# Head outputs transposed by identity products on 64 rows and projected by one product per tile, with the sequence norms, the units and the last group in another order

## What was changed

The transposed head outputs are laid out with the two images of a tile side by side in the columns and both halves of the features in the 128 rows, so that one product of 128 rows by 128 columns projects a tile. Until now the two halves were added up in PSUM by four products of 64 rows by 64 columns. The four transposes of a group become sixteen products with a 64-row identity. The output weights are loaded as [128, 128] instead of twice.

Apart from that, calls stand in another order: the reading of the third set of sequence norms moves from the attention of group 3 into that of group 4; the copy of the low half of the transposed keys stands ahead of the sums of routing rows; and in the last groups, the second norm of group 7, the choice of experts, the routing and the units are placed anew among the chunks, with two more key copies ahead of the last table of experts.

```diff
-            for b in range(2):
-                sp.dma_start(wp2[L * b:L * b + L, :, :], w_out).then_inc(S["ld_attn"], 16)
+            for k in range(2):
+                sp.dma_start(wp[L * k:L * k + L, :], w_out[:, k, :]).then_inc(S["ld_attn"], 16)
...
 # TensorE, t_ot
-                    mm = pe.transpose(banks[bank_of(g)][:, P * t:P * t + P],
-                                      o_sb[:, g % 2, t].rearrange("p b j d -> p (b j d)"), ident[:, :])
+                    for b in range(2):
+                        for k in range(2):
+                            r = slice(L * k, L * k + L)
+                            mm = pe.matmul(banks[bank_of(g)][r, P * t + L * b:P * t + L * b + L],
+                                           o_sb[r, g % 2, t, b].rearrange("p j d -> p (j d)"), ident[r, r],
+                                           start=True, stop=True)
...
 # TensorE, t_y
-                    for k in range(2):
-                        for b in range(2):
-                            r = slice(L * b, L * b + L)
-                            c = P * t + L * k
-                            mm = pe.matmul(banks[bank_of(g)][r, D * t:D * t + D], oT[r, 0, c:c + L], wp2[r, k, :],
-                                           start=(k == 0), stop=(k == 1))
+                    mm = pe.matmul(banks[bank_of(g)][:, D * t:D * t + D], oT[:, 0, P * t:P * t + P], wp[:, :],
+                                   start=True, stop=True)
...
 # VectorE, loop over groups (d_route is split into d_slots and d_rows)
+                if g == 4:
+                    seq_norms_out(2)
                 if nxt:
                     d_cx(g + 1)
                 d_o(g, 0)
...
                 d_o(g, 1)
-                if g == 3:
-                    seq_norms_out(2)
                 if g == 1:
                     ln1_stats(GROUPS - 1)
+                if g >= 2:
+                    d_slots(g - 2)
+                if nxt:
+                    d_bT(g + 1)
+                if g >= 2:
+                    d_rows(g - 2)
                 if g - 3 in LAST:
                     d_chosen(LAST.index(g - 3))
-                if g >= 2:
-                    d_route(g - 2)
-                if nxt:
-                    d_bT(g + 1)
...
 # VectorE, last groups
             d_ln2(G)
+            key_copy(4)
+            d_ln2_apply(G)
             d_top(G - 1)
-            d_ln2_apply(G)
-            key_copy(4)
-            d_route(G - 1)
             key_copy(5)
...
 # ScalarE, last groups
             f_xT(3)
             store_chunk(0)
+            e_sel(G - 1)
             f_h(2)
             f_y(1)
-            e_sel(G - 1)
+            e_rstd2(G)
             f_xT(4)
             store_chunk(1)
-            e_rstd2(G)
...
 # TensorE, last groups
             f_tp(3)
+            t_l(G - 1)
             f_m1(2)
             f_m2(1)
-            t_l(G - 1)
             f_tp(4)
             f_m1(3)
             f_m2(2)
             t_x2(G)
-            t_route(G - 1)
             f_tp(5)
-            t_l(G)
             f_m1(4)
             f_m2(3)
...
+            t_l(G)
             f_tp(6)
             f_m1(5)
             f_m2(4)
+            t_route(G - 1)
...
```

More of the change, by code:

```diff
@@ L124, in vit_tower_kernel @@
         wqv = sb("wqv", [P, 2 * D])
-        wp2 = sb("wp2", [P, 2, D])
+        wp = sb("wp", [P, D])
         selT = sb("selT", [P, E])
@@ L654, in _ @@
             store_chunk(2)
+            f_h(4)
+            f_y(3)
             e_sel(G)
-            for n in range(4, CHUNKS):
+            f_xT(6)
+            store_chunk(3)
+            for n in range(5, CHUNKS):
                 f_h(n)
@@ L931, in d_route, with d_slots @@
             def d_route(g):
+                d_slots(g)
+                d_rows(g)
+            def d_slots(g):
                 ts = slice(GT * g, GT * g + GT)
@@ L940, in d_route, with d_rows @@
                                   ALU.mult).then_inc(S["route_read"], 1)
+            def d_rows(g):
+                ts = slice(GT * g, GT * g + GT)
                 dve.wait_ge(S["route_read"], g + 1)
@@ L1023, in _ @@
             d_cx(0)
+            gate_out(GROUPS - 2)
+            d_cc(0)
             gate_inner(GROUPS - 1)
-            d_cc(0)
-            gate_out(GROUPS - 2)
             d_bT(0)
@@ L1095, in _ @@
             d_route(G - 2)
+            if G - 2 in LAST:
+                d_counts(LAST.index(G - 2))
             key_copy(2)
@@ L1098, in _ @@
             d_ln2(G)
+            key_copy(4)
+            d_ln2_apply(G)
             d_top(G - 1)
-            d_ln2_apply(G)
-            key_copy(4)
-            d_route(G - 1)
             key_copy(5)
             if G - 2 in LAST:
-                d_units(LAST.index(G - 2))
+                d_begun(LAST.index(G - 2))
+                d_chosen(LAST.index(G - 2))
             d_top(G)
+            key_copy(6)
+            d_route(G - 1)
+            key_copy(7)
             if G - 2 in LAST:
                 d_etab(LAST.index(G - 2))
-            key_copy(6)
-            if G - 1 in LAST:
-                d_units(LAST.index(G - 1))
             d_route(G)
-            key_copy(7)
+            key_copy(8)
             d_units(BLOCKS - 1)
-            if G - 1 in LAST:
-                d_etab(LAST.index(G - 1))
-            key_copy(8)
+            key_copy(9)
+            key_copy(10)
             d_etab(BLOCKS - 1)
-            for n in range(9, CHUNKS):
+            for n in range(11, CHUNKS):
                 key_copy(n)
-                if n - 9 in range(BLOCKS):
-                    d_pos_y(n - 9)
+                if n - 11 in range(BLOCKS):
+                    d_pos_y(n - 11)
                 if n in combine_after:
@@ L1224, in t_bt @@
                 if g == 4:
+                    pe.wait_ge(S["bm_s"], 4 * 2 + 1)
+                if g == 5:
                     pe.wait_ge(S["bm_dve"], 3)
@@ L1369, in t_bm @@
                 pe.wait_ge(S["bm_s"], 4 * (i + 1))
+                if i == 2:
+                    pe.wait_ge(S["xT_copied"], NORM_GROUPS[i] + 1)
                 pe.transpose(banks[bank][:, c + P:c + P + n], seqmax_b[0:n, :], ident[0:n, 0:n])\
@@ L1389, in _ @@
             t_n2(1)
+            embed(GROUPS - 2)
             t_bt(0, 0)
             t_bt(0, 1)
-            embed(GROUPS - 2)
             for g in range(GROUPS - 1):
@@ L1399, in _ @@
                 t_s(g, 0)
+                if g - 4 in LAST:
+                    t_row(LAST.index(g - 4))
                 if g == 0:
@@ L1413, in _ @@
                     t_a2(g + 1)
+                    if g == 4:
+                        t_bm(2)
                     t_at(g + 1, 0)
@@ L1421, in _ @@
                     t_at(g + 1, 1)
-                if g == 3:
-                    t_bm(2)
                 if old:
@@ L1428, in _ @@
                     t_bt(g + 1, 1)
-                if g - 3 in LAST:
-                    t_row(LAST.index(g - 3))
             def f_tp(n):
@@ L1479, in _ @@
             t_s(G, 0)
+            if G - 4 in LAST:
+                t_row(LAST.index(G - 4))
             t_y(G - 1)
@@ L1501, in _ @@
             t_x2(G)
-            t_route(G - 1)
             f_tp(5)
-            t_l(G)
             f_m1(4)
             f_m2(3)
-            if G - 2 in LAST:
-                t_row(LAST.index(G - 2))
+            t_l(G)
             f_tp(6)
@@ L1511, in _ @@
             f_m2(4)
+            t_route(G - 1)
+            if G - 2 in LAST:
+                t_row(LAST.index(G - 2))
             f_tp(7)
-            if G - 1 in LAST:
-                t_row(LAST.index(G - 1))
-            t_route(G)
             f_m1(6)
             f_m2(5)
+            t_route(G)
             f_tp(8)
@@ L1520, in _ @@
             f_m2(6)
+            f_tp(9)
+            f_m1(8)
+            f_m2(7)
             t_row(BLOCKS - 1)
-            for n in range(8, CHUNKS):
+            for n in range(9, CHUNKS):
                 if n + 1 < CHUNKS:
```

## The computation

```python
h = patches_to_tokens(x)                       # tanh(softplus) gate, W3, position code
# attention within each image, 8 heads of 16, queries = keys, negative squared distances as scores
xn = layernorm(h); qk, v = split(xn @ W_qkv)
scale = 1 / (norm_of_all_q * max_over_image(norm(xn)) + 1e-10)
attn = softmax(100 * score(qk, qk) * scale)
out = (attn @ v).transpose(0, 2, 1, 3).reshape(b, t, dim)
h = h + out @ W_proj + b_proj
# experts: each token to the two with the largest sigmoid(xn @ expert_sel.T)
xn = layernorm(h)
h = h + sum over the two experts e of w[e] * (relu(xn @ keys[e]) @ values[e])
```

## Where the time went without the edit

| | |
|---|---|
| measured time, median of 3 | 302.37 us |
| profiled execution, its own time | 301.66 us |
| its span in the trace | 299.8 us |
| TensorE matmuls busy | 249.4 us (83%) |
| VectorE busy | 194.3 us (65%) |
| ScalarE busy | 179.6 us (60%) |
| GpSimd busy | 150.8 us (50%) |
| mean granted TensorE clock | 0.926 |
| chain that ended last: TensorE | 60% of the span |
| chain that ended last: VectorE | 13% of the span |
| GpSimd's gathers waiting for stored chunks (y_rows) | 18.9 us in 2 waits, the longest 15.8 us |

### Profiler output for the unedited kernel

One profiled execution on the slowest core, in us unless ns is written; L12 is line 12 of the kernel. 1 busy time (PEld: TensorE's weight loads), 2 busy tenths in 40 slices (PEclk: granted clock), 3 DMA queues, 4 the chain that ended last, 5 costly groups with the idle time before them and its releaser, 6 DMA issues.

```text
span 299.8 us, 9332 instructions
## 1 busy us (share of the span) xinstructions
PE 249.4 (83%) x3173; PEld 212.6 (71%) x3173; DVE 194.3 (65%) x833; ACT 179.6 (60%) x379; POOL 150.8 (50%) x165
## 2 busy tenths in 40 slices
PE   7999997999999799989899799899999888850000
PEld 3455566888898688868799798799999877840000
DVE  3668898579797939898986777862354635532220
ACT  2379988777878467856545535667777665630000
POOL 5604420021127472747476477501777567777760
PEclk9999999999999879999999869999999999995555
DMA  6999996000001010104445457867999989873230
GB/s 162 347 386 401 331 297 185 2 3 2 4 10 57 21 55 11 58 18 129 120 130 155 145 147 233 258 185 206 268 267 269 279 231 271 244 215 101 61 104 10
DMA packets 69789, 47.81 MB, mean 159 GB/s; under 512 B 6384, under 2 KB 65392, under 8 KB 69488
## 3 DMA queue, kind: packets, MB, share of 16 engines
q1 hardware_dynamic: 44528, 28.35, 31.4%
q10 hardware_dynamic: 21120, 10.49, 12.0%
q0 software_dynamic: 4096, 8.40, 9.6%
HBM read 24.14 MB, written 23.07 MB: 157 GB/s over the span
## 4 chain that ended last, share of the span: by engine, by line
PE 60%; DVE 13%; issue 6%; POOL 5%; DMA 5%; ACT 5%; SPq 3%; POOLq 0%; DVEq 0%; ACTq 0%
PE bank L1453 10%; PE bank L1472 9%; PE bank L1139 9%; PE bank L1295 6%; POOL arena_a L369 5%; PE bank L1255 5%; PE bank L1441 4%; PE bank L1193 4%; PE bank L1157 2%; PE bank L1152 2%; PE bank L1269 2%; SPq L277 2%; DMA arena_a<-y_rows,pos_y 2%; DMA y_rows<-yb 2%; PE bank L1178 2%
## 5 line engine op out<-in xcount | busy, mean ns | idle before, releaser
L363 POOL DMA_INDIRECT xg_rows<-xn,pos_u x64 | 62.2, 972 | 49.0 <-DVE pos_u L944 31.9
L369 POOL DMA_INDIRECT arena_a<-y_rows,pos_y x64 | 60.8, 950 | 37.9 <-DMA y_rows<-yb 18.9
L1453 PE MATMUL bank<-arena_a,arena_b 128*128 128x128 f32 x320 | 44.1, 282 | 4.6 <-ACT arena_a L606 2.9
L1472 PE MATMUL bank<-values_sb,arena_b 128*128 x320 | 43.5, 280 | 0.9 <-ACT yb L620 0.9
L1453 PEld LDWEIGHTS bank<-arena_a,arena_b 128*128 128x128 f32 x320 | 39.7, 195 | 6.3 <-ACT arena_a L606 3.5
L1472 PEld LDWEIGHTS bank<-values_sb,arena_b 128*128 128x128 f32 x320 | 39.8, 195 | 1.2 <-issue 1.1
L1082 DVE SCALAR_TENSOR_TENSOR h<-arena_a,topw,h 128x128 f32<-128x128 f32 x32 | 11.3, 352 | 42.4 <-DMA arena_a<-y_rows,pos_y 42.4
L1001 DVE COPY arena_b<-keys_sb 128x128 f32 x160 | 26.9, 241 | 15.6 <-issue 9.2
L613 ACT ACTIVATE arena_b<-bank 128x512 f32<-128x512 f32 x40 | 23.9, 597 | 18.3 <-PE bank L1453 17.8
L329 POOL TENSOR_TENSOR rstd<-veps,mhalf 128x4 f32<-128x4 f32 x8 | 8.3, 1037 | 48.7 <-DVE veps L761 48.7
L620 ACT ACTIVATE yb<-bank 128x512 f32<-128x512 f32 x40 | 23.9, 597 | 14.1 <-PE bank L1472 13.2
(11 more groups left out here) (160 smaller groups left out, 472.8 us busy)
## 6 DMA issues: line engine op xcount, KB each, us to landing
arena_a<-xg_rows SPq DMA_DIRECT2D x160, 64.0 KB
y_rows<-yb ACTq DMA_DIRECT2D x40, 256.0 KB
xg_rows<-zeros SPq DMA_DIRECT2D x24, 256.0 KB, 4.0
arena_a<-patches_t SPq DMA_DIRECT2D x8, 512.0 KB, 9.0
keys_sb<-keys_t SPq DMA_DIRECT2D x1, 2048.0 KB, 13.3
values_sb<-values_t SPq DMA_DIRECT2D x1, 2048.0 KB, 17.6
tokens_out<-arena_a SPq DMA_DIRECT2D x7, 256.0 KB, 2.9
xg_rows<-xn,pos_u POOLq DMA_INDIRECT x64, 2.2
```

Of the source, the lines that this page charges most:

```text
L363: pool.indirect_dma_start(xg_dram[b], bass.IndirectOffsetOnAxis(ap=pos_u[:, k, t:t + 1], axis=0), xn[:, t, :], None).then_inc(S[f"scat{b}" ...
L369: pool.indirect_dma_start(yg[:, t % YR, k, :], None, y_dram[block_of(t)], bass.IndirectOffsetOnAxis(ap=pos_y[:, k, t:t + 1], axis=0))\
L1453: mm = pe.matmul(banks[HID_BANK][:, P * t:P * t + P], keyc[:, n % KR, t], xgT[:, n % 2, P * t:P * t + P], start=True, stop=True)
L1472: mm = pe.matmul(banks[Y_BANK][:, P * t:P * t + P], hexT[:, n % 2, P * t:P * t + P], values_sb[:, bass.ds(e, 1), :].rearrange("p a d -> p ...
```

## Measured

The kernel now needs 3.2% less time.

The changed kernel takes 293.13 us (median of 4 runs, 292.07 to 293.78) where the kernel before takes 302.54 us beside it: a ratio of 0.9682 with a 95% interval of 0.9652 to 0.9712, so 9.4 us less. The profiled execution has a span of 291.9 us, 7.9 us less than before; its own time is 293.78 us against 301.66 us.

The account below looks back on a forecast made before the run. TensorE was taken to set the pace where the change acts, at 60% of the chain that ended last. Terms of 5 + 5 + 1.5 = 11.5 us, less about 1 us kept by VectorE, gave 291.9 us, between 286.5 and 299 us.

Parts of the forecast that it names:

- the new products: Projection and transposes on TensorE: 1.00 us less and 0.36 us more, about 0.64 us a group, 5 us over eight groups.
- the last groups: Second norm of group 7 moved ahead of group 6's choice of experts: 3 us of stall plus most of 3 us of clock, 5 us.
- 1.5 us for group 3: Group 3: only the norms' way back moves, winning 1.5 us, a share of the 2.9 us lost to the low clock.
- let VectorE keep 1 us: VectorE, busy 13.53 us of 15.8 us in group 3, will keep about 1 us of the 11.5 us sum.
- The stall: Last groups: TensorE stalls about 4 us for the second norm of group 7; 3 us of it counted as won.
- The low clock: Before the last group's chunks: TensorE ran 6 us at a clock of 0.50, costing 3 us, most of it to go.
- The other side: Less work per group: TensorE waits for VectorE, clock falls in five groups at 2.9 us each, about 304.5 us; slower 0.06.
- the forecast's side: Whole kernel: faster, at 291.9 us, with most of the last group's low clock going as idle time goes; chance 0.88.
- That a chunk stored earlier ends the kernel as much earlier: Last gathers wait for stored chunks, so a chunk stored earlier ends the kernel earlier by about as much.

## Afterwards

### Why the prediction was right in its sum and off in its terms

The kernel was forecast at 291.9 us, between 286.5 and 299 us, and takes 293.1 us where it took 302.5 us. The forecast added 5 us for the new products, 5 us for the last groups and 1.5 us for group 3, and let VectorE keep 1 us. The main cause of the gain is the new order of the calls: with the old transposes and projection kept and the new order alone the kernel took 295.7 us, 6.5 us less than the kernel before (a ratio of 0.9784, 0.9709 to 0.9858). The products bring the other 3 us. That the sum came within 1.2 us is in part luck: the products were put 2 us too high, and the waits of group 3, if anything, too low.

**The products were forecast to give 5 us, 0.64 us in each of eight groups. They gave about 3 us.** Putting the old ones back into the changed kernel cost 1.0% of the time, and adding the new ones to the kernel before gave 0.9%, or 1.2% when products of zeros that nothing reads filled three of its waits; each figure is uncertain by 0.6 to 0.8%. TensorE saves 0.4 to 0.5 us a group, not 0.64: the projection fell from 1.89 to 0.89 us as forecast (in the loop over groups from 1.90 to 1.00 us), but the sixteen products with the 64-row identity took 1.08 us, not 0.95 us, where the four transposes took 0.6 us. The step that failed is that this is worth its length in every group. Groups 1 and 2 took 13.25 and 12.91 us before and take 12.89 and 12.88 us after, and from the start of the loop to that of group 3 it is 37.3 us before and 37.5 us after. The timeline of ScalarE in group 2 shows it, first before, then after (the exponentials, the first norm of a later group, and the squares that the next norms wait for):

```profile
76.07 1.09 ACT L493 ACTIVATE arena_a<-bank 128x512 f32<-128x512 f32 x2 [0.52 <-PE bank L1255]
77.04 1.64 ACT L429 ACTIVATE xn<-h,shift,rstd 128x128 f32<-128x128 f32 x4
79.05 0.38 ACT L454 ACTIVATE arena_b<-bank 128x256 f32<-128x256 f32 x1 [0.38 <-PE bank L1193]
```

```profile
76.21 1.09 ACT L493 ACTIVATE arena_a<-bank 128x512 f32<-128x512 f32 x2 [0.52 <-PE bank L1273]
77.18 1.64 ACT L429 ACTIVATE xn<-h,shift,rstd 128x128 f32<-128x128 f32 x4
78.72 0.37 ACT L454 ACTIVATE arena_b<-bank 128x256 f32<-128x256 f32 x1
```

Before, ScalarE waited 0.38 us for the products that follow the projection. They now come 0.9 us earlier in the group, but ScalarE is still busy with the exponentials and the norm, so that only part of it is won: counted from the start of the group, TensorE reaches its transposes of the head outputs, the last work of the group, 0.50 us earlier (after 11.80 and not 12.30 us), and these take 0.47 us longer. In groups 4 to 6 the products gave 0.5 to 0.7 us each with the waits filled (14.47 to 13.97, 15.12 to 14.50 and 14.48 to 13.81 us), but in the new order 0.72 us in group 4, nothing in group 5 and 0.3 us in group 6 (14.59 to 13.87, 13.90 to 13.99 and 15.20 to 14.91 us). In the first fourteen chunks, where the projections of the last two groups stand among the chunks, they gave 1.2 us either way (41.65 to 40.48 us, 39.15 to 37.99 us).

The Trainium skill's page "TensorEngine Tiling (Array Packing)" says under "Key Properties" that the tiles of the array work independently, different ones side by side. The trace agrees: with the same 128 columns streamed, each of the 32 instructions of the old projection, on 64 rows and 64 columns of the array, took 59 ns (1.89 us in all), against 111 ns for each of the eight of a chunk's key products (0.89 us). The 32 of the new transposes, with 64 columns streamed, took 34 ns each (1.08 us).

**The last groups were forecast to give 5 us and gave 4 to 5 us.** With them alone put back in the old order the kernel took 298.2 us, 5 us more by the medians and 3.7 us by the ratio (0.9803, 0.9678 to 0.9928), and its first fourteen chunks took 42.7 us instead of 38.0 us, 4.7 us more. The parts were misread, though. The stall was taken for about 4 us, but TensorE's wait for the second norm of group 7 was 1.87 us. The low clock was priced at 3 us, but cost some 2 us: with the wait filled by products of zeros, TensorE came from the third to the fifth product with the values in 9.90 instead of 11.98 us. From the third to the fourth, which took 7.90 us before, the new order takes 2.91 us, since the wait is gone and the routing no longer stands in that step. It gives back 2.4 us two products later (4.98 us against 2.59 us), where TensorE now waits 1.63 us. The profile puts that wait down to a copy of rows by ScalarE, which ended at 170.51 us; but the product also needs the chunk's keys, and VectorE's copy of those, behind the choice of experts of group 7, ended only at 171.39 us (the timelines of TensorE and VectorE after):

```profile
171.50 1.13 PE L1473 MATMUL bank<-arena_a,arena_b 128*128 128x128 f32 x8 [1.63 <-ACT arena_a L606]
```

```profile
170.76 0.63 DVE L1014 COPY arena_b<-keys_sb 128x128 f32 x4 [0.48 <-issue]
```

**The clock and the waits behind group 3 were forecast at 1.5 us and gave 1.7 to 2.6 us.** With the norms' way back put into group 3 again the kernel took 295.75 us, 2.6 us more by the medians; in its profiled run, the shortest, groups 3 to 7 took 1.7 us longer. A wait of 1.63 us and a clock of 0.93 in the next group came back with it. So the forecast was near, and at most some 1 us too small. The clock's fall did not come back whole, as the kernel before had 0.60 for 7.3 us there; what else in the change keeps it up is open. The earlier copy of the transposed keys was not put back alone, nor were some calls of the first stage that the change also moves, but the loop over groups starts at 49.9 us before and 49.8 us after.

**The clock's price.** Filling three waits of the kernel before with products of zeros, and nothing else, brought the granted clock behind them from 0.60 and 0.50 to 1.00. The page "TensorE: Matmul & The Clock Gate" of the Trainium skill says under "What's actually happening" that the lower of two clock levels is the default and that activity lifts it; this experiment agrees. The time fell to a ratio of 0.9912 (0.9882 to 0.9943), some 2.7 us less, or 2.3 us by the medians (302.8 and 300.5 us). So some 2.7 us of the 9.4 us can be had by the clock alone. The forecast had priced the two stretches at 2.9 and 3 us, as the lost share of the clock times its length; where they lay they cost some 1.9 us (31.94 to 29.99 us from the transposes of group 4 to those of group 6) and 2.1 us, and 1.0 us of that was given back behind the fourteenth chunk.

**The other side was seen in another kernel, in part of its runs.** The strongest case against the forecast was that less work a group leaves TensorE waiting, so that the clock falls in five groups, for 304.5 us (by its own terms, 14.5 us lost and 10.5 us won, it is 306.4 us). With the new products alone, in the old order, seven of eleven runs took 303.3 to 309.5 us, at mean granted clocks of 0.924 and less, and in the profiled one, the longest, the clock fell to 0.90, 0.77 and 0.69 in three groups in a row. The other four took 298.4 to 301.2 us, and what sets the seven apart is not shown. With three waits filled by products of zeros, four runs of four lay between 294.6 and 297.9 us, which fits the waits as the cause and does not prove it. With the new order the clock stayed at 1.00 in groups 3 and 4, with the old products too, so the forecast's side held.

**That a chunk stored earlier ends the kernel as much earlier** held for most of it. The fourteenth product with the values came 10.0 us earlier, the end of the span 7.9 us. The 2.1 us between were lost on TensorE, and the 1 us that VectorE was to keep did not foresee them. From the fourteenth to the last product with the values TensorE stood idle for 5.3 us in both kernels, but was busy for 60.1 us instead of 58.2 us: behind a wait of 2.5 us for the rows of a chunk its granted clock was 0.81 over 9 us, where it stayed at 1.00 before. What held up those rows was not tried in a run; by the chain of waits of the kernel after they come behind gathered results, which VectorE adds between its key copies.

### What to carry to other kernels

When an engine's work is cut, look up which engine the next step waits for when it is done: here 1 us less of projection gave 0.4 us in group 1 and nothing in group 2, where ScalarE was still in its exponentials and norms. A short wait of TensorE can cost as much again as itself when the clock falls behind it, here about 2 us behind 1.7 and 1.9 us of waiting; to price that, fill the wait with products nobody reads, rather than multiply the low clock by its length, which gave 5.9 us where 2.7 us were to be had. Test the parts of a change in both directions: with the products alone runs of the same kernel lay 11 us apart, and with the waits gone they gave 3 us. And look up what else the waiting instruction needs when the engine that a profile names was done long before.

### What was not expected of the hardware

Waits of 0.75 and 0.95 us in one group of 15.8 us, on a TensorE that was otherwise busy, stood ahead of a stretch at a granted clock of 0.60, whereas in the changed kernel one of 1.21 us in the same place left it at 1.00. One and the same kernel, that with the new products alone, took 298.4 to 301.2 us in runs at a mean granted clock of 0.933 to 0.946 and 303.3 to 309.5 us at 0.896 to 0.924. And sixteen products on 64 rows with an identity took 1.08 us, nearly twice the 0.6 us of the four whole transposes they replace.
